# Attention of a four-stage kernel: the layer norm and the maxima in another order on VectorE, the maxima's transfer on ScalarE, the first score pass and the last projection on TensorE

## Chip, cores and metric

One core of one Trainium2 chip. The metric is the device time of the whole kernel in microseconds, a median of several runs. A core has five engines with queues of their own, each worked off in program order: TensorE (matmuls), VectorE, ScalarE, GpSimd and SyncE (SP, which issues most DMAs here). They meet at semaphores.

## The reference, cut to what matters

The kernel computes two transformer layers for 32 sequences of 256 tokens of width 128: attention, a mixture of experts, a state-space layer and a channel mix. Only the first, attention, is touched:

```python
q_blhd = jnp.einsum('bld,dhk->blhk', x_bld, Wq)
latent_bll = jnp.einsum('bld,dc->blc', x_bld, Wkv_down)
k_blhd = jnp.einsum('blc,chk->blhk', latent_bll, Wk_up)
v_blhd = jnp.einsum('blc,chk->blhk', latent_bll, Wv_up)
attn = jnp.einsum('bqhd,bkhd->bhqk', q_blhd, k_blhd) / jnp.sqrt(jnp.asarray(HD, dtype=x_bld.dtype))
attn = jax.nn.softmax(jnp.where(mask, attn, neg_inf), axis=-1)
y_blhd = jnp.einsum('bhqk,bkhd->bqhd', attn, v_blhd)
return jnp.einsum('bqhd,hdo->bqo', y_blhd, Wout)
...
h = _layernorm(x, axis=-1) * (1 + ca) + sa
x = x + ga * _L0_attn_ref(h, L0_attn_Wq, L0_attn_Wkv_down, L0_attn_Wk_up, L0_attn_Wv_up, L0_attn_Wout)
```

There are 16 heads of 64, a latent of width 32, and a causal mask.

## The kernel before

Attention goes through the 32 sequences one by one; a step works on sequence n and, beside it, on the next two. The 16 heads go in 8 pairs (p) and 4 groups (g, two pairs each). Each engine's order is written out by hand in a function `step(n, par, left)`: a loop of 15 rounds runs it twice a round for n = 0 to 29 (`left=2`), then once for n = 30 (`left=1`: no sequence n+2) and once for n = 31 (`left=0`).

What a sequence goes through, by the names in the code (line numbers are those of the profile):

- The layer norm, two steps ahead. TensorE: `mean` (279) and `var` (284) into the PSUM tile `psM`. VectorE: `center` (567) and `normalize` (572, 574: `xc` times `rstd`, then scaled and shifted into `H`). ScalarE: `square` (468) and `inv_std` (472, 474), which gives `rstd`.
- Queries and latent. TensorE: `query` for two halves of the heads (311), `latent` (290), `latent_tokens` (297). ScalarE copies the high parts (`query_hi` 485, `latent_hi` 478), VectorE the low ones (`query_lo` 590, `latent_lo` 580). SP moves each half of the queries into `Q` by twelve DMAs (448).
- The maxima, one step ahead. TensorE: a score pass `scores(n+1, ., p)` for each pair into `psS` (325 to 332). VectorE: `maximum` (595, 598) reads `psS`; there is one `psS`, so score pass p waits for the maximum of pair p-1 (320). After pair 7: `max_split` (604, 607) on VectorE, `max_t` (377) on TensorE, `max_copy` on ScalarE (489), which issues a DMA to DRAM at once (491, "the transfer out"). `max_move` (495, 496) waits for that DMA and issues the one that puts the negated maxima into two rows of `Q` ("the transfer in").
- Attention itself. TensorE: `scores_t(n, ., p)` (341, 343), the transposed scores less the maxima, into `psT`; pair 0 waits for the transfer in (338). ScalarE: `softmax_exp` (502), GpSimd: the causal mask (554). TensorE: `values` of a group (358) into `psC`, with the denominators; ScalarE: `inv_den` (506, 508), their reciprocals; VectorE: `context` (612); TensorE: `project` (369), four groups into `psY`; VectorE: `residual` (617) adds to `X`.

So in a step TensorE's queue holds, for each pair, a score pass of the next sequence and the transposed scores of this one, with values, projections and the layer norm's and queries' matmuls between them. At its end stand `values(n, 3)`, `project(n, 2)`, `latent_tokens(n+2)`, `mean(n+3)` and `project(n, 3)`.

Of the kernel before, what the change touches and what calls it, by code (L numbers as in the profile page):

```python
# [25 lines left out]
GROUPS = HEADS // 4  # L26
# [132 lines left out]
def attention(nc, w, S):  # L159
# [10 lines left out]
    with ExitStack() as ctx:  # L170
# [101 lines left out]
        with nc.Block() as block:  # L272

            @block.tensor
            def _(pe):
                def mean(n, first=False):
                    if not first:
                        pe.wait_ge(lat_lo, n)
                    nc.tensor.matmul(psM[:, 0:SEQ], S.meanw[:], S.X[:, ds(n * SEQ, SEQ)],
                                     start=True, stop=True).then_inc(mean_done, 1)  # L280
# [118 lines left out]
                max_t(0)  # L399
                pe.wait_ge(nm_done, 1)  # L400
                mean(2)
                def step(n, par, left=2):


                    for p in range(PAIRS):
                        if p < 4 and left:
                            scores(n + 1, 1 - par, p)
                        scores_t(n, par, p)
                        if p == 1 and left == 2:
                            var(n + 2)  # L410
                        if p == 3 and left == 2:
                            query(n + 2, par, 0)
                        if p == 5:
                            project(n, 0)
                        if p >= 2 and p % 2 == 0:
                            values(n, par, p // 2 - 1)
                        if 3 <= p < 7 and left:
                            scores(n + 1, 1 - par, p + 1)
                    if left == 2:
                        query(n + 2, par, 1)  # L420
                    if left:
                        max_t(n + 1)
                    project(n, 1)
                    if left == 2:
                        latent(n + 2, par)
                    values(n, par, GROUPS - 1)
                    project(n, 2)
                    if left == 2:
                        latent_tokens(n + 2, par)
                        mean(n + 3)  # L430
                    project(n, 3)

                pe.wait_ge(S.loaded_x[1], 16)
# [30 lines left out]
            @block.scalar  # L464
            def _(act):
                def square(n):
                    act.wait_ge(xc_done, n + 1)
                    nc.scalar.activation(sq[:], xc[:], ACT.Square).then_inc(sq_done, 1)

                def inv_std(n):  # L470
                    act.wait_ge(var_done, n + 1)
                    nc.scalar.activation(lnv[:], psM[:, 0:SEQ], ACT.Ln, bias=S.eps[:, 0:1]).then_inc(lnv_done, 1)
                    act.wait_ge(lnv_done, n + 1)
                    nc.scalar.activation(rstd[:], lnv[:], ACT.Exp, scale=-0.5).then_inc(rstd_done, 1)

                def latent_hi(n, par):
                    act.wait_ge(lat_done, n + 1)
                    nc.scalar.copy(lat[0:3 * LD, par, :, :],
                                   psM[0:3 * LD, 0:SEQ].unsqueeze(1).broadcast_to([3 * LD, 2, SEQ])).then_inc(lat_hi, 1)

                def query_hi(t, half, first=False):
                    act.wait_ge(q_done, t * 2 + (half + 1))
                    if not first:
                        act.wait_ge(q_moved[half], t * Q_MOVE)
                    nc.scalar.copy(Qh[:, half, :, :], psQ[:, :].rearrange("p (h q) -> p h q", h=2)).then_inc(q_hi, 1)

                def max_copy(n):
                    act.wait_ge(mt_done, n + 1)
                    nc.scalar.copy(nm[:], psM[0:2 * HEADS, 0:SEQ]).then_inc(nm_done, 1)
                    act.wait_ge(nm_done, n + 1)  # L490
                    act.dma_start(nm_dram.rearrange("a h q -> (a h) q"), nm[:].bitcast(F32)).then_inc(nm_out, 16)

                def max_move(t, par):

                    act.wait_ge(nm_out, t * 16 + 16)
                    act.dma_start(Q[3 * LD:3 * LD + 2, par, :, :].bitcast(F32), nm_dram).then_inc(nm_moved, 16)

                def softmax_exp(n, p):
                    act.wait_ge(st_done, n * PAIRS + (p + 1))
                    if p % 2 == 0:  # L500
                        act.wait_ge(pv_done, n * GROUPS + (p // 2 - 1 + PV0))
                    nc.scalar.activation(prob[:, p % 4, :], psT[:, 0:768], ACT.Exp).then_inc(exp_done, 1)  # L502

                def inv_den(n, g):
                    act.wait_ge(pv_done, n * GROUPS + (g + 1 + PV0))
                    nc.scalar.activation(lden[:], psC[:, SEQ:512], ACT.Ln).then_inc(lden_done, 1)  # L506
                    act.wait_ge(lden_done, n * GROUPS + (g + 1))
                    nc.scalar.activation(rden[:], lden[:], ACT.Exp, scale=-1.0).then_inc(rden_done, 1)

                nc.scalar.preload_act_table_set("natural_log_exp_and_others")  # L510
                for n in range(2):
                    square(n)
                    inv_std(n)
                    latent_hi(n, n)
                    for half in range(2):
                        query_hi(n, half, first=(n == 0))
                max_copy(0)
                max_move(0, 0)

                nc.scalar.copy(S.spare[:, 4:5], S.eps[:, 0:1]).then_inc(exp_done, EXP0)  # L520
                def step(n, par, left=2):
                    for p in range(PAIRS):
                        if p >= 3 and p % 2 == 1:
                            inv_den(n, (p - 3) // 2)
                        if p == 1 and left == 2:
                            square(n + 2)
                        softmax_exp(n, p)
                        if p == 1 and left == 2:
                            inv_std(n + 2)
                        if p == 3 and left == 2:  # L530
                            query_hi(n + 2, 0)
                    if left:
                        max_copy(n + 1)
                    if left == 2:

                        query_hi(n + 2, 1)
                        latent_hi(n + 2, par)
                    inv_den(n, GROUPS - 1)
                    if left:
                        max_move(n + 1, 1 - par)  # L540

                with nc.scalar.Fori(0, NSEQ // 2 - 1) as j:
                    for par in range(2):
                        step(j * 2 + par, par)
                step(NSEQ - 2, 0, left=1)
                step(NSEQ - 1, 1, left=0)
                act.wait_ge(nm_moved, NSEQ * NM_MOVE)

# [15 lines left out]
            def _(dve):  # L564
# [45 lines left out]
                def context(n, g):  # L610
                    dve.wait_ge(rden_done, n * GROUPS + (g + 1))
                    nc.vector.tensor_tensor(cn[:, g, :], psC[:, 0:SEQ], rden[:], ALU.mult).then_inc(ctx_done, 1)  # L612
# [19 lines left out]
                for p in range(PAIRS):  # L632
# [5 lines left out]
                    if p == 2:  # L638
                        latent_copy(1, 1)
                max_split(0)  # L640
                def step(n, par, left=2):
                    for p in range(PAIRS):
                        if p == 5:
                            context(n, 1)
                        for pair in BESIDE[p]:
                            if left:
                                maximum(n + 1, pair)
                            if pair == 0 and left == 2:
                                center(n + 2)
                            if pair == 3:  # L650
                                context(n, 0)
                        if p == 1 and left == 2:
                            normalize(n + 2, par)
                        if p == 3 and left == 2:
                            query_lo(n + 2, 0)
                        if p == 6 and left:
                            max_split(n + 1)
                        if p == 7:
                            context(n, 2)
                    if left == 2:  # L660
                        query_lo(n + 2, 1)
                        latent_lo(n + 2, par)
                        latent_copy(n + 2, par)
                    context(n, GROUPS - 1)
                    residual(n)

                with nc.vector.Fori(0, NSEQ // 2 - 1) as j:
# [1785 lines left out]
```

## Time and profile before

| | us |
|---|---|
| median of 3 runs | 2104.63 (2104.46 to 2108.76) |
| the profiled execution, its own time | 2101.58 |
| its span, first to last instruction | 2099.8 |
| TensorE busy | 1714.4 (82%) |
| VectorE busy | 1453.4 (69%) |
| ScalarE busy | 1268.8 (60%) |
| GpSimd busy | 710.9 (34%) |
| end of the first attention step to end of the thirtieth | 693.38 |

Attention fills the first two fifths of the span, to about 837 us. A row of the timeline reads: start and duration in us, engine, line, operation, the tile written and the tiles read, size, and in brackets how long the engine was idle before and what released it. PE is TensorE (PEld its weight loads), DVE VectorE, ACT ScalarE, ACTq and SPq the DMAs that ScalarE and SP issue. The ends of matmuls are modelled, and back-to-back matmuls overlap, so the distance from start to start tells more than a duration.

### The profile page before, as it was taken

The page shows a single profiled execution, that of the slowest core. Times are in us where ns is not written, and L with a number is a line of the kernel's source. Part 1 is how long each engine was busy: PE and PEld are TensorE (multiplying, and loading weights), DVE is VectorE, ACT ScalarE, POOL GpSimd, SP SyncE. Part 2 cuts the span into 40 slices and gives each one's busy share as a digit, 9 for nine tenths or more (in the row PEclk, how much of TensorE's full clock was granted, in tenths as well). Part 3 has the DMA queues.
Part 4 walks back from the last instruction along what each step waited for, and adds up shares of the span by engine and source line. Part 5 has one row for each costly group of instructions (what it writes and reads, how often), then busy time and mean ns, then how long its engine had stood idle before and what let it go on. Part 6 is the DMA issues. An engine that isn't in the chain of part 4 may idle for free. (4 is left out here: it accounts for less than half of the span.)

```text
span 2099.8 us, 34964 instructions
## 1 busy us (share of the span) xinstructions
PE 1714.4 (82%) x10299; PEld 1039.5 (50%) x10299; DVE 1453.4 (69%) x2845; ACT 1268.8 (60%) x2117; POOL 710.9 (34%) x827
## 2 busy tenths in 40 slices
PE   6799999999999997667629999657888888888777
PEld 4566666666666664344417777532333333333232
DVE  3455555555555553577766777437999999999788
ACT  2355555555555554566637777327777777776688
POOL 0122212222122222255555777324334334333122
PEclk9799999999999999788859999877999999999899
DMA  6222222222222230311142333420000000000001
GB/s 223 68 63 69 71 67 71 65 67 71 69 71 65 66 72 20 52 41 40 39 90 79 98 94 95 135 68 1 1 0 1 1 1 1 0 1 1 0 35 45
DMA packets 124348, 111.17 MB, mean 53 GB/s; under 512 B 26224, under 2 KB 116400, under 8 KB 123568
## 3 DMA queue, kind: packets, MB, share of 16 engines
q1 hardware_dynamic: 110560, 88.04, 16.8%
q0 software_dynamic: 9216, 19.02, 2.8%
q10 hardware_dynamic: 4496, 3.36, 0.8%
q14 instruction: 61, 0.50, 0.1%
q8 instruction: 15, 0.25, 0.0%
HBM read 31.51 MB, written 28.51 MB: 29 GB/s over the span
## 5 line engine op out<-in xcount | busy, mean ns | idle before, releaser
L554 POOL TENSOR_SCALAR_AFFINE_SELECT prob<-prob 128x512 f32<-128x512 f32 x256 | 163.4, 638 | 653.5 <-ACT prob L502 653.5
L502 ACT ACTIVATE prob<-psT 128x768 f32<-128x768 f32 x256 | 207.5, 811 | 230.2 <-PE psT L343 228.9
L2072 DVE TENSOR_TENSOR_SCAN K_s<-A_s,psD_s 128x514 f32<-128x514 f32 x262 | 319.1, 1218 | 23.0 <-ACT A_s L1920 21.1
L1800 PE MATMUL psY_s<-M_s,diag 128*128 128x512 f32 x520 | 267.4, 596 | 0.0
L595 DVE TENSOR_REDUCE mx<-psS 128x2 f32<-128x256 f32 x256 | 108.4, 423 | 179.2 <-PE psS L328 178.1
L1786 PE MATMUL psC_s<-Ch,sel_s 128*128 128x512 f32 x262 | 147.5, 564 | 88.2 <-DVE M_s L2080 83.5
L1333 POOL DMA_INDIRECT rows_out<-yr_b,slot_b x160 | 163.0, 1019 | 85.4 <-issue 50.7
L1920 ACT ACTIVATE A_s<-dtx,negA 128x512 f32<-128x512 f32 x264 | 181.0, 711 | 0.2
L1786 PEld LDWEIGHTS psC_s<-Ch,sel_s 128*128 128x128 f32 x262 | 49.5, 189 | 265.5 <-DVE M_s L2080 261.7
L598 DVE TENSOR_REDUCE mx<-psS 128x2 f32<-128x512 f32 x256 | 174.3, 681 | 0.0
L2080 DVE TENSOR_TENSOR M_s<-K_s,psC_s 128x512 f32<-128x512 f32 x261 | 172.6, 661 | 0.0
L1081 POOL DMA_INDIRECT rows_in<-HT_m,idx_m x128 | 129.4, 1011 | 116.5 <-DVE HT_m L1187 80.0
L341 PE MATMUL psT<-Q,lat 128*128 128x512 f32 x256 | 124.6, 487 | 18.0 <-DMA Q<-nm_dram 13.2
L325 PE MATMUL psS<-lat,Q 128*128 128x256 f32 x256 | 104.2, 407 | 27.6 <-DVE mx L598 21.5
L358 PE MATMUL psC<-prob,lat_tok 128*32 128x256 f32 (+1 forms) x2048 | 110.4, 333 | 2.7 <-POOL prob L554 1.9
L1800 PEld LDWEIGHTS psY_s<-M_s,diag 128*128 128x128 f32 x520 | 99.2, 191 | 22.2 <-issue 10.1
L331 PE MATMUL psS<-lat,Q 128*128 128x256 f32 x256 | 108.4, 424 | 0.0
L358 PE MATMUL psC<-prob,ones 128*32 128x256 f32 (+1 forms) x2048 | 107.4, 327 | 0.0
L506 ACT ACTIVATE lden<-psC 128x256 f32<-128x256 f32 x128 | 49.0, 383 | 90.2 <-PE psC L358 90.2
L325 PEld LDWEIGHTS psS<-lat,Q 128*128 128x128 f32 x256 | 48.7, 190 | 89.7 <-DVE mx L598 64.1
L369 PE MATMUL psY<-cn,wvo 128*128 128x256 f32 x256 | 82.8, 405 | 9.4 <-DVE cn L612 9.4
L328 PE MATMUL psS<-mask_s,identb 128*128 128x384 bf16 x256 | 88.2, 345 | 0.0
(383 smaller groups left out, 4254.0 us busy)
## 6 DMA issues: line engine op xcount, KB each, us to landing
Q<-Qh SPq DMA_DIRECT2D x512, 64.0 KB, 2.0
Q<-Ql SPq DMA_DIRECT2D x256, 64.0 KB, 2.0
rows_b<-rows_in SPq DMA_DIRECT2D x44, 260.0 KB, 2.8
routed<-rows_out SPq DMA_DIRECT2D x16, 512.0 KB, 4.7
out<-X SPq DMA_DIRECT2D x16, 256.0 KB, 2.0
X<-in_x SPq DMA_DIRECT2D x1, 3584.0 KB, 16.5
rows_out<-yr_b,slot_b POOLq DMA_INDIRECT x160, 2.4
rows_in<-tails SPq DMA_DIRECT2D x8, 256.0 KB, 6.3
```

The source lines that it names most:

```text
L325: nc.tensor.matmul(psS[:, 0:SEQ], late[0], lat[:, par, 0, :], start=True, stop=False)
L358: last = nc.tensor.matmul(psC[LD * q:LD * (q + 1), first:off + SEQ], lat_tok[:, par, kb, :] if off == 0 else ones[:], weights[:, 0:2, k, : ...
L502: nc.scalar.activation(prob[:, p % 4, :], psT[:, 0:768], ACT.Exp).then_inc(exp_done, 1)
L554: nc.gpsimd.affine_select(out=near, in_=near, compare_op=ALU.is_ge, fill=zero, base=0, pattern=[[0, 2], [0, 2], [1, P]], channel_multiplier=-1
L598: nc.vector.tensor_reduce(mx[:, 1, 2 * p:2 * p + 2], psS[:, :].rearrange("p (h q) -> p h q", h=2)[:, :, 0:SEQ], AX, ALU.max).then_inc(max_ ...
L1081: nc.gpsimd.indirect_dma_start(rows_in[:, :], bass.IndirectOffsetOnAxis(ap=idx[:, t % 4, k, s:s + 1], axis=0), HT[:, t % 4, k, s, :], None ...
L1333: nc.gpsimd.indirect_dma_start(rows_out[:, :], bass.IndirectOffsetOnAxis(ap=slot[:, b % 4, s:s + 1], axis=0), yr[:, b % 2, s, :], None).th ...
L1786: nc.tensor.matmul(psC[:, k % 2, :], sel[:, k, :], Ch[:, par, :], start=True, stop=True).then_inc(cb_done, 1)
L1800: nc.tensor.matmul(psY[:, par, :], diag[:, k, :], M[:, k % 4, :], start=(k == 0), stop=(k == NST - 1)).then_inc(acc_done, 1)
L1920: nc.scalar.activation(A[:, k % ADEEP, :, 1:ROW], dtx[:, par, :, 1:ROW], ACT.Exp, scale=negA[:, k:k + 1]).then_inc(a_done, 1)
L2072: nc.vector.tensor_tensor_scan(K[:, k % 4, :, :].rearrange("p s t -> p (s t)"), A[:, k % ADEEP, :, :].rearrange("p s t -> p (s t)"), steps ...
L2080: nc.vector.tensor_tensor(M[:, k % 4, :].rearrange("p (s t) -> p s t", s=SPT), K[:, k % 4, :, 1:ROW], psC[:, k % 2, :].rearrange("p (s t) ...
```

## The change

Four places in the program, all in attention. VectorE's `normalize(n+2)` goes from pair 1 to pair 2 of the step, behind the maximum of pair 2. Score pass 0 of the next step goes into the step before, between the mean and the last projection, and its maximum between the last context and the residual; both are done once ahead of the loop for the first step. ScalarE's `max_move` goes ahead of the last `inv_den`. No instruction is added or removed.

```diff
                 mean(2)
+                scores(1, 1, 0)
                 def step(n, par, left=2):
                     for p in range(PAIRS):
-                        if p < 4 and left:
+                        if 1 <= p < 4 and left:
                             scores(n + 1, 1 - par, p)
...
                         mean(n + 3)
+                        scores(n + 2, par, 0)
                     project(n, 3)
...
-                    inv_den(n, GROUPS - 1)
                     if left:
                         max_move(n + 1, 1 - par)
+                    inv_den(n, GROUPS - 1)
...
                 max_split(0)
+                maximum(1, 0)
                 def step(n, par, left=2):
...
                         for pair in BESIDE[p]:
-                            if left:
+                            if left and pair > 0:
                                 maximum(n + 1, pair)
...
-                        if p == 1 and left == 2:
+                        if p == 2 and left == 2:
                             normalize(n + 2, par)
...
                     context(n, GROUPS - 1)
+                    if left == 2:
+                        maximum(n + 2, 0)
                     residual(n)
```

VectorE in the middle of a step, before: the maximum of pair 1 (its two reductions into `mx`), the layer norm, the maximum of pair 2 (line numbers of the changed kernel are two to five higher).

```order
L595 TENSOR_REDUCE mx<-psS 128x2
L598 TENSOR_REDUCE mx<-psS 128x2
L572 TENSOR_TENSOR xc<-xc,rstd 128x256
L574 ISA
L574 TENSOR_SCALAR H<-xc,mod 128x256
L594 REGISTER_ALU
L595 TENSOR_REDUCE mx<-psS 128x2
L598 TENSOR_REDUCE mx<-psS 128x2
```

The same place now:

```order
L597 TENSOR_REDUCE mx<-psS 128x2
L600 TENSOR_REDUCE mx<-psS 128x2
L596 REGISTER_ALU
L597 TENSOR_REDUCE mx<-psS 128x2
L600 TENSOR_REDUCE mx<-psS 128x2
L574 TENSOR_TENSOR xc<-xc,rstd 128x256
L576 ISA
L576 TENSOR_SCALAR H<-xc,mod 128x256
```

The two rows of the layer norm have moved behind the maximum of pair 2.

TensorE at the seam between two steps (`psQ<-wlat,H` is `latent_tokens`, `psM<-X,meanw` the mean, `psS` a score pass, `psY` the last projection, `psT` the first transposed scores; the ISA rows are waits), before:

```order
L297 MATMUL psQ<-wlat,H 128x32 x2
L279 ISA
L279 MATMUL psM<-X,meanw 128x256
L368 REGISTER_ALU
L369 MATMUL psY<-cn,wvo 128x256
L318 ISA
L320 REGISTER_ALU
L325 MATMUL psS<-lat,Q 128x256
L326 MATMUL psS<-lat,Q 128x128
L327 MATMUL psS<-lat,Q 128x128
L328 MATMUL psS<-mask_s,identb 128x384
L331 MATMUL psS<-lat,Q 128x256
```

And now:

```order
L318 ISA
L320 REGISTER_ALU
L325 MATMUL psS<-lat,Q 128x256
L326 MATMUL psS<-lat,Q 128x128
L327 MATMUL psS<-lat,Q 128x128
L328 MATMUL psS<-mask_s,identb 128x384
L331 MATMUL psS<-lat,Q 128x256
L332 MATMUL psS<-mask_s,identb 128x128
L368 REGISTER_ALU
L369 MATMUL psY<-cn,wvo 128x256
L338 ISA
L341 MATMUL psT<-Q,lat 128x2x2x128
```

Score pass 0 stands right behind the mean, and the last projection, with its wait for the last context, between it and the first transposed scores.

ScalarE at the end of a step (`lat` is the latent's copy, `lden` and `rden` the last reciprocal, the row with DMA the transfer in), before:

```order
L478 CAST lat<-psM 96x512
L505 REGISTER_ALU
L506 ACTIVATE lden<-psC 128x256
L508 ACTIVATE rden<-lden 128x256
L495 ISA
L496 DMA Q<-nm_dram 2x4096
```

And now:

```order
L480 CAST lat<-psM 96x512
L497 ISA
L498 DMA Q<-nm_dram 2x4096
L507 REGISTER_ALU
L508 ACTIVATE lden<-psC 128x256
L510 ACTIVATE rden<-lden 128x256
```

The transfer in, with its wait for the transfer out, stands ahead of the last reciprocal.

## Rows read from the trace of the kernel before

**Rows 1.** Stretches of time: length, then busy time (instructions) of TensorE to GpSimd, clock, DMA.

```profile
98.80:792.18 693.38, 649.60 (x6383) 444.18 (x6382) 396.76 (x871) 370.76 (x667) 148.09 (x232) 1.00 0.29 69
```

**Rows 2.** Waits in attention, 98 to 838 us: total, times, longest.

```profile
PE psS L325 <- DVE mx L598: 18.1, 43, 0.6
...
PE psT L341 <- DMA Q<-nm_dram: 8.3, 25, 1.1
```

**Rows 3.** Timeline, middle of a step: start, duration, operation, idle before and releaser.

```profile
317.86 0.39 PE L325 MATMUL psS<-lat,Q 128*128 128x256 f32 x1
...
319.23 0.86 PE L358 MATMUL psC<-prob,lat_tok 128*32 128x256 f32 x16
319.25 0.42 DVE L572 TENSOR_TENSOR xc<-xc,rstd 128x256 f32<-128x256 f32 x1 [1.44 <-ACT rstd L474]
...
319.86 0.42 DVE L574 TENSOR_SCALAR H<-xc,mod 128x256 f32<-128x256 f32 x1 [0.19 <-DVE xc L572]
...
320.52 0.68 DVE L598 TENSOR_REDUCE mx<-psS 128x2 f32<-128x512 f32 x1
...
321.26 0.39 PE L325 MATMUL psS<-lat,Q 128*128 128x256 f32 x1 [0.52 <-DVE mx L598]
```

**Rows 4.** Timeline, the step without a layer norm: values, score pass 3, transposed scores.

```profile
796.91 0.86 PE L358 MATMUL psC<-prob,lat_tok 128*32 128x256 f32 x16
...
798.35 0.39 PE L325 MATMUL psS<-lat,Q 128*128 128x256 f32 x1
...
799.08 0.48 PE L341 MATMUL psT<-Q,lat 128*128 128x512 f32 x1
```

**Rows 5.** Timeline, seam between two steps.

```profile
333.54 0.31 ACTq L491 DMA_DIRECT2D nm_dram<-nm  x1
...
334.50 0.58 ACT L478 CAST lat<-psM 96x512 fp32r<-96x512 f32 x1
...
336.32 0.24 ACTq L496 DMA_DIRECT2D Q<-nm_dram  x1
...
336.57 0.68 PE L279 MATMUL psM<-X,meanw 128*128 x2
...
337.03 0.42 DVE L612 TENSOR_TENSOR cn<-psC,rden 128x256 f32<-128x256 f32 x1
...
337.51 0.70 PE L369 MATMUL psY<-cn,wvo 128*128 128x256 f32 x2 [0.26 <-DVE cn L612]
...
337.86 0.47 PE L325 MATMUL psS<-lat,Q 128*128 128x256 f32 x1
...
339.17 0.50 PE L341 MATMUL psT<-Q,lat 128*128 128x512 f32 x1 [0.31 <-DMA Q<-nm_dram]
...
339.87 0.39 PE L325 MATMUL psS<-lat,Q 128*128 128x256 f32 x1
...
341.73 0.39 PE L325 MATMUL psS<-lat,Q 128*128 128x256 f32 x1
```

**Rows 6.** Landing times of line 491 (transfer out), then of line 448 (queries' moves).

```profile
DMA to landing us min/median/max: 1.4/1.5/2.3
...
DMA to landing us min/median/max: 2.0/2.0/3.1
```

**Rows 7.** Timeline: SP's last moves of either half, and score pass 4.

```profile
332.63 0.60 SPq L448 DMA_DIRECT2D Q<-Ql  x1
...
342.99 0.60 SPq L448 DMA_DIRECT2D Q<-Ql  x1
...
346.96 0.47 PE L325 MATMUL psS<-lat,Q 128*128 128x256 f32 x1
```

**Rows 8.** Timeline, the first step: SP's loads, transfer in, its user.

```profile
67.61 1.94 SPq L455 DMA_DIRECT2D rbias<-in_rbias  x4
...
69.68 0.48 ACTq L496 DMA_DIRECT2D Q<-nm_dram  x1
...
74.77 0.79 PE L341 MATMUL psT<-Q,lat 128*128 128x512 f32 x1 [4.93 <-DMA Q<-nm_dram]
```

## The prediction

> **What bounds the kernel now.** I read the table of stretches first. From the end of the first attention step to the end of the thirtieth, 693.38 us hold 29 steps, 23.91 us each, and TensorE is busy for 649.60 of them at granted clock 1.00, the 2.4 GHz level; VectorE has 396.76 and ScalarE 370.76 [rows 1]. So attention is bound by TensorE's queue in program order, and the only time an order can win there is TensorE's idle time: 43.78 us, 1.51 us a step. Then I read the waits, to see who owns that idle time: matmuls of a score pass waited 18.1 us for VectorE's maxima, and the first transposed scores of a step 8.3 us for the DMA that brings the maxima back into Q [rows 2]. Then the timeline of one step, to see where the two stand. There are two places, and the change touches just these.
>
> Place one, inside the step. The values of group 0 start at 319.23, and the next matmul, score pass 3, starts at 321.26 after 0.52 us idle, released by the maximum of pair 2 [rows 3]. Its scores had been issued at 317.86. VectorE was held by the layer norm: it stood in front of that maximum, ran at 319.25 and 319.86 (after 1.44 us of waiting for ScalarE's rstd), and only then did the maximum end, at 320.52 + 0.68 = 321.20 [rows 3].
>
> Place two, the seam between two steps. Mean at 336.57; then 0.26 us idle until VectorE has the last context (337.03 + 0.42 = 337.45); last projection at 337.51; score pass 0 at 337.86; then 0.31 us idle until the maxima's transfer lands; first transposed scores at 339.17 [rows 5]. ScalarE issued that transfer at 336.32, behind the last reciprocal of the denominators, though the transfer out that it needs had been issued at 333.54 [rows 5] and such transfers take 1.5 us [rows 6].
>
> **The change part by part.** Nothing is added or removed; instructions change places.
>
> *Layer norm behind the maximum of pair 2.* Without the norm in front, that maximum starts when its scores are there. From one score pass to the next that waits for its maximum is 341.73 - 339.87 = 1.86 us [rows 5], so the maximum permits score pass 3 at 317.86 + 1.86 = 319.72, long before TensorE is through with the values. What is late next is TensorE itself. How soon it issues score pass 3 after the values is shown by the last step that has score passes, which is the only one without a layer norm: 798.35 - 796.91 = 1.44 us [rows 4], with no wait. Now it is 321.26 - 319.23 = 2.03 us [rows 3]. Gain 0.59 us. The moved norm runs after the maximum, from about 319.7 to 320.7 (0.42 + 0.19 + 0.42 us, rstd being there since 319.25). Queued behind it is the maximum of pair 3, whose scores come at 319.23 + 1.44 + about 0.8 = 321.4: cover 0.7 us. The query projection that reads H comes later still on TensorE, after score pass 3 and its transposed scores. The norm runs in 30 steps; the first lies ahead of the stretch of [rows 1], and I leave it out: 29 x 0.59 = 17.1 us.
>
> *Score pass 0 ahead of the last projection, its maximum ahead of the residual.* Score pass 0 can follow the mean at once. It waits for queries and for the latent of its sequence and for the eighth maximum of the step; all of them are complete by then: the last move of these queries was issued at 332.63 and landed 2.0 us later [rows 6, 7], the latent's second half is VectorE work that precedes the last context at 337.03 [rows 5], and the eighth maximum precedes the maxima's transfer. Its start: at the latest when the mean's 0.68 us are over, 337.25; at the earliest 0.35 us after its start, as score pass 0 follows the projection today, 336.92 [rows 5]. I take 337.1, 0.75 us earlier than 337.86. A score pass holds TensorE for 799.08 - 798.35 = 0.73 us [rows 4]: the projection starts at 337.83, with its context ready since 337.45. The 0.26 us wait is gone, covered by the score pass, and the projection itself needs some 0.35 to 0.5 us: TensorE is ready for the first transposed scores at 338.2 to 338.35. On VectorE the maximum of pair 0 ends in time for score pass 1 at 337.1 + 1.86 = 338.96, against 339.87 now; the residual behind it slides by some 0.4 us, and its next reader is a projection in the middle of the next step.
>
> *The maxima's transfer ahead of the last reciprocal.* ScalarE's latent copy ends at 334.50 + 0.58 = 335.08 [rows 5]; the transfer out lands at 333.54 + 1.5 = 335.04 [rows 5, 6]. So the transfer in is issued at about 335.1 instead of 336.32, and with 339.17 - 336.32 = 2.85 us from issue to its user [rows 5] it serves TensorE at 337.95, before TensorE is ready (338.2 to 338.35). Behind its wait on ScalarE stands the last reciprocal, whose values end only at about 335.7; cover 0.6 us. On the DMA engines it now stands in front of the next queries' moves from SP instead of among them.
>
> So the first transposed scores start at about 338.3 instead of 339.17: 0.87 us. This passes on. From them to score pass 2, by way of the exponential, it takes 341.73 - 339.17 = 2.56 us [rows 5]: 338.3 + 2.56 = 340.86. Through the maxima it is 337.1 + 2 x 1.86 = 340.82. Both give about 0.87 against 341.73. There are 30 such seams: 30 x 0.87 = 26.1 us. The bounds: 0.5, if the transfer or the projection eats 0.35 of it, and 1.0, if the mean yields at the earliest time.
>
> **Sum.** 17.1 + 26.1 = 43.2 us. That is about the whole idle time of [rows 1]; it can be since a gap also costs the overlap that back-to-back matmuls have. The profiled execution took 2101.58 us, 3 below the median 2104.63 of the runs; 2101.58 - 43.2 = 2058.4, and for the median 2104.63 - 43.2 = 2061.4.
>
> **The rivals.**
> *A transfer ends last after all.* Two are near. The transfer out took up to 2.3 us somewhere in the program [rows 6]; then the one in is issued at 335.85 and serves at 338.7, and a seam yields 0.47: 17.1 + 14.1 = 31 us, 2073. And the moves of the queries' second half, the last issued by SP at 342.99 and landed 2.0 us later at 344.99, are needed by score pass 4 at 346.96 [rows 7]; that comes 0.59 + 0.87 earlier now, 345.50: 0.5 us of room are left of 2.0. A landing of 3.1 us, the longest seen [rows 6], would take 0.6 us back in every step: 18 us, 2079. For it: the room is small. Against: median and minimum are both 2.0.
> The Trainium skill, page "SBUF — State Buffer", section "The DMA setup-cost knee", says that every transfer pays a roughly fixed 2 us whatever its bytes. This trace does not agree for the transfer out, which landed 1.5 us after its issue; by the page the transfer in would serve at 338.4, next to TensorE's own time, and the sum would lose at most 3 us.
>
> *Only one of the two places pays.* If rstd came late, the norm would stand in front of the maximum of pair 3 with its wait as it now stands in front of pair 2: place one moves and gains nothing, 2078.5. Against: 0.7 us of cover. If another wait fills the seam, only 17 us remain, 2087.5.
>
> *Slower.* In the first step the transfer in was issued at 69.68 and its user started at 74.77, 5.1 us, 4.93 of them idle on TensorE, with SP issuing loads around it [rows 8]. If issuing it next to the start of SP's twelve moves did this each time, the first transposed scores would start at 335.1 + 5.1 = 340.2, 1.03 later than now; less 0.59, 0.44 us lost 30 times: 2118. It decides from 4.66 us on. Against: today it is issued among these moves and takes 2.85.
>
> *Nothing changes*, if the idle time moves as a whole to a place that I don't see; nothing in the rows speaks for it.
>
> **How the numbers follow.** Forecast 0.77 (2055 to 2072); a transfer ends last 0.09 (2070 to 2079); one place only 0.06 (2078 to 2088); nothing 0.03; slower 0.05. The range 2055 to 2077 leaves out less than 2 in 10. A measurement can tell about 0.2%, 4.2 us, from no change: faster 0.92, same 0.03, slower 0.05.
>
> **What would show it.** Right: score pass 3 starts 1.44 us after the values, with no wait for the maximum; steps of about 22.45 us; the transfer in issued 1.5 to 1.6 us after the transfer out; no wait of a projection for the last context; the first transposed scores within 0.5 us of the last projection. Wrong: a wait of score pass 4 for a DMA, the first transposed scores still waiting for theirs, ScalarE's last reciprocal late, or a step above 23 us.

## The result

The changed kernel takes 2052.61 us (median of 4 runs, 2050.49 to 2053.57) where the kernel before, timed beside it, takes 2106.70 us: a ratio of 0.9745 (95% interval 0.9733 to 0.9758), 54 us less. Beside later runs of the kernel before, the changed kernel came to 0.9763, 0.9737 and 0.9755. The forecast was faster by 43 us, 2061 us, with a range of 2055 to 2077: the direction and the two places were right, the size too small, and the time lies below the range.

The stretch of 29 steps, to set beside [rows 1]; columns as there.

```profile
97.91:741.94 644.03, 632.02 (x6382) 445.87 (x6380) 407.05 (x871) 371.35 (x667) 147.79 (x232) 1.00 0.31 74
```

It lasts 644.03 us instead of 693.38: a step is 22.21 us instead of 23.91. TensorE's idle time in it has gone from 43.78 us to 12.01; the clock is 1.00 in both. So 49.35 us were won in the stretch. The first step won 0.9 and the last two 2.2 more, by when the first and the last residual start (97.91 and 783.87 now, 98.80 and 836.26 before): 52.4 us in attention. The stages behind attention, which the change does not touch, took 1263.06 us in the profiled execution of before and 1266.05 in that of after, so the two profiled executions differ by 49.5 us; the medians differ by 54.1.

The middle of a step of the changed kernel, to set beside [rows 3]; the lines of VectorE and ScalarE are two higher. Columns: start, duration, engine, line, operation.

```profile
322.12 0.38 PE L325 MATMUL psS<-lat,Q 128*128 128x256 f32 x1
...
323.23 0.68 DVE L600 TENSOR_REDUCE mx<-psS 128x2 f32<-128x512 f32 x1
323.46 0.86 PE L358 MATMUL psC<-prob,lat_tok 128*32 128x256 f32 x16
323.83 0.41 DVE L574 TENSOR_TENSOR xc<-xc,rstd 128x256 f32<-128x256 f32 x1
...
324.44 0.64 POOL L556 TENSOR_SCALAR_AFFINE_SELECT prob<-prob 128x512 f32<-128x512 f32 x1 [1.11 <-ACT prob L504]
324.44 0.78 DVE L576 TENSOR_SCALAR H<-xc,mod 128x256 f32<-128x256 f32 x1 [0.19 <-DVE xc L574]
324.90 0.39 PE L325 MATMUL psS<-lat,Q 128*128 128x256 f32 x1
```

The maximum of pair 2 ends at 323.91, a microsecond before it is wanted; score pass 3 follows the values after 324.90 - 323.46 = 1.44 us, with no wait. It was 2.03.

The seam of the changed kernel, to set beside [rows 5].

```profile
314.98 0.31 ACTq L493 DMA_DIRECT2D nm_dram<-nm  x1
...
316.45 0.23 ACTq L498 DMA_DIRECT2D Q<-nm_dram  x1
...
318.00 0.68 PE L279 MATMUL psM<-X,meanw 128*128 x2
318.33 0.47 PE L325 MATMUL psS<-lat,Q 128*128 128x256 f32 x1
318.46 0.42 DVE L614 TENSOR_TENSOR cn<-psC,rden 128x256 f32<-128x256 f32 x1
319.18 0.65 PE L369 MATMUL psY<-cn,wvo 128*128 128x256 f32 x2
...
319.48 0.58 PE L341 MATMUL psT<-Q,lat 128*128 128x512 f32 x1
319.53 0.68 DVE L600 TENSOR_REDUCE mx<-psS 128x2 f32<-128x512 f32 x1
320.13 0.48 DVE L619 SCALAR_TENSOR_TENSOR X<-psY,mod,X 128x256 f32 x1
320.27 0.39 PE L325 MATMUL psS<-lat,Q 128*128 128x256 f32 x1
...
322.12 0.38 PE L325 MATMUL psS<-lat,Q 128*128 128x256 f32 x1
```

The transfer in is issued 1.47 us after the transfer out, the last projection waits for nothing, the first transposed scores follow 0.30 us behind it, and from the mean to score pass 2 it takes 322.12 - 318.00 = 4.12 us. Before it was 341.73 - 336.57 = 5.16 us [rows 5].

### The profile page after: what moved, and what is told of

It is laid out like the page before. It is cut to its first block and busy times, and to the rows that moved or that the text cites. A ratio compares the mean times of both kernels' runs of the same rounds, so it can differ in the third digit from the quotient of the medians.

```text
span 2050.4 us, 34979 instructions
## 1 busy us (share of the span) xinstructions
PE 1694.2 (83%) x10299; PEld 1039.1 (51%) x10299; DVE 1463.9 (71%) x2845; ACT 1269.0 (62%) x2117; POOL 710.9 (35%) x827
## 5 line engine op out<-in xcount | busy, mean ns | idle before, releaser
L358 PEld LDWEIGHTS psC<-prob,lat_tok 128*32 128x32 f32 x2048 | 54.1, 109 | 61.4 <-issue 35.8
```

The lines of the kernel that those rows point to most:

```text
L358: last = nc.tensor.matmul(psC[LD * q:LD * (q + 1), first:off + SEQ], lat_tok[:, par, kb, :] if off == 0 else ones[:], weights[:, 0:2, k, : ...
```

## The experiments

**One place at a time.** The first kernel moves only the layer norm.

```diff
-                        if p == 1 and left == 2:
+                        if p == 2 and left == 2:
                             normalize(n + 2, par)
```

> Only the layer norm is moved; the seam is as before. Theory A (the two places add up, each is TensorE's own idle time): score pass 3 starts 1.44 us after the values instead of 2.03, 29 to 30 times 0.59 = 17 to 18 us less than before, about 2089 us, steps of 23.3 us. Theory B (the norm's wait comes back elsewhere, as a late query or a late maximum of pair 3): 2100 to 2107 us. The norm's second operation should again last about 0.78 us instead of 0.41, since it meets GpSimd's mask as in the changed kernel.

Measured: 2089.54 us against 2104.89, 0.9917 (0.9897 to 0.9937), 15 us less. The stretch of 29 steps:

```profile
100.25:778.05 677.80, 645.00 (x6383) 444.28 (x6382) 407.32 (x870) 370.92 (x667) 148.19 (x232) 1.00 0.29 70
```

23.37 us a step, 0.54 less than before. Theory A holds but for a tenth. In place one score pass 3 follows the values by 1.44 us in every step, the whole 0.59 us; the seam, unchanged in its order, gives 0.05 of it back, as the values of group 0 start 6.63 us after the mean instead of 6.58 (averages over 29 seams).

The fourth kernel is its complement: the whole seam, with the layer norm in its old place.

```diff
-                        if p == 2 and left == 2:
+                        if p == 1 and left == 2:
                             normalize(n + 2, par)
```

(against the changed kernel)

> Both parts of the seam, the norm in its old place. Theory A: 30 seams of 1.12 us and 3 us in the first and the last two steps, 36 us, 2070 us; with the layer norm's 17.5 us that makes the whole of the change, 54 us. If the 11 us by which the prediction fell short came from an interplay of norm and seam, this kernel would stand near the predicted 26 us, 2080 us.

Measured: 2069.91 us, 0.9819 (0.9800 to 0.9838), 35 us less.

```profile
100.72:761.60 660.88, 634.08 (x6381) 445.35 (x6380) 396.05 (x872) 371.35 (x667) 147.82 (x232) 1.00 0.30 72
```

22.79 us a step, 1.12 less than before. The two places add up: 0.54 + 1.12 = 1.66 of the 1.70 us that the whole change wins in a step. The shortfall of the prediction is thus in the seam, for which it had 0.87; an interplay makes 0.04 at most.

**The seam taken apart.** The second kernel has score pass 0 and its maximum early, but the transfer in and the norm in their old places (the edit is against the changed kernel).

```diff
+                    inv_den(n, GROUPS - 1)
                     if left:
                         max_move(n + 1, 1 - par)
-                    inv_den(n, GROUPS - 1)
...
-                        if p == 2 and left == 2:
+                        if p == 1 and left == 2:
```

> Score pass 0 and its maximum are early, as in the changed kernel, but the transfer in stands behind the last reciprocal and the norm in its old place. Theory A (at the seam two chains end within some tenths of each other, the maxima through VectorE and the transfer, so that either part alone gives next to nothing): the first transposed scores still start about 2.85 us after an issue that has not moved, nothing in an even-to-odd seam, 0 to 0.3 us in a loop-back seam, 2102 to 2107 us. Theory B (the order on TensorE and VectorE pays by itself): 30 x 1.1 = 33 us, 2074 us.

Measured: 2102.18 us, 0.9977 (0.9966 to 0.9988), 3 us less; 23.86 us a step. The third kernel is the kernel before with only the transfer in early (the edit is against the kernel before).

```diff
-                    inv_den(n, GROUPS - 1)
                     if left:
                         max_move(n + 1, 1 - par)
+                    inv_den(n, GROUPS - 1)
```

> Only the transfer in is early; score pass 0, its maximum and the norm stand as before. Theory A: the first transposed scores start 0.5 us earlier, but score pass 1 waits for a maximum that still stands behind the residual, so score pass 2 starts as before: 0 to 0.17 us a seam, 2102 to 2107 us. Theory B (the transfer is what the seam waits for): 30 x 0.5 = 15 us, 2092 us.

Measured: 2099.96 us, 0.9971 (0.9953 to 0.9988), 5 us less; 23.74 us a step. Apart, the two parts of the seam win 3 and 5 us, hardly more than a measurement can tell; together they win 35. Two seams show why, set beside the seam of [rows 5]. They are followed to the values of group 0, for which TensorE needs both the first transposed scores, by way of two exponentials, and the first score passes, which stand ahead of them in its queue. In the seam of [rows 5] the values started 6.50 us after the mean:

```profile
343.07 0.86 PE L358 MATMUL psC<-prob,lat_tok 128*32 128x256 f32 x16
```

With the early score pass alone, in the seam with the median wait:

```profile
383.05 0.68 PE L279 MATMUL psM<-X,meanw 128*128 x2
383.38 0.47 PE L325 MATMUL psS<-lat,Q 128*128 128x256 f32 x1
...
384.22 0.65 PE L369 MATMUL psY<-cn,wvo 128*128 128x256 f32 x2
385.70 0.50 PE L341 MATMUL psT<-Q,lat 128*128 128x512 f32 x1 [0.83 <-DMA Q<-nm_dram]
...
387.30 0.50 PE L341 MATMUL psT<-Q,lat 128*128 128x512 f32 x1 [0.32 <-ACT prob L504]
...
388.00 0.47 PE L325 MATMUL psS<-lat,Q 128*128 128x256 f32 x1
...
389.61 0.86 PE L358 MATMUL psC<-prob,lat_tok 128*32 128x256 f32 x16 [0.17 <-POOL prob L556]
```

Score pass 0 and the projection are done early, and TensorE then waits for the transfer, which was issued as late as before: in all thirty seams, 0.40 to 1.18 us. The first transposed scores start 385.70 - 383.05 = 2.65 us after the mean, as before (2.66, the median of all seams). Score pass 2 is earlier, at 4.95 us, but that is of no use: the next transposed scores wait for ScalarE's exponential, the values for the mask behind it, and they start after 6.56 us. With the early transfer alone:

```profile
333.69 0.68 PE L279 MATMUL psM<-X,meanw 128*128 x2
...
334.62 0.70 PE L369 MATMUL psY<-cn,wvo 128*128 128x256 f32 x2 [0.26 <-DVE cn L612]
334.97 0.47 PE L325 MATMUL psS<-lat,Q 128*128 128x256 f32 x1
335.52 0.48 DVE L617 SCALAR_TENSOR_TENSOR X<-psY,mod,X 128x256 f32 x1 [0.95 <-PE psY L369]
335.79 0.48 PE L341 MATMUL psT<-Q,lat 128*128 128x512 f32 x1
...
336.99 0.39 PE L325 MATMUL psS<-lat,Q 128*128 128x256 f32 x1 [0.60 <-DVE mx L598]
...
338.84 0.38 PE L325 MATMUL psS<-lat,Q 128*128 128x256 f32 x1
...
340.09 0.86 PE L358 MATMUL psC<-prob,lat_tok 128*32 128x256 f32 x16
```

The first transposed scores start 0.5 us earlier, as expected, and it is lost at once: score pass 1 waits for a maximum that stands behind the residual, and score pass 2 starts 338.84 - 333.69 = 5.15 us after the mean, as before, and the values after 6.40. Two chains cross the seam, one through the transfer and one through the maxima. On average over 29 seams the values start 6.58 us after the mean in the kernel before, 6.54 when the transfer alone holds them (second kernel), 6.50 when the maxima alone do (third kernel), and 5.46 with both parts (fourth kernel). On average the chains end within a tenth of each other, and a step gets shorter by much only when both do.

The fifth kernel is the changed kernel with one exchange on VectorE: the maximum of pair 0 stands behind the residual again.

```diff
                     context(n, GROUPS - 1)
-                    if left == 2:
-                        maximum(n + 2, 0)
                     residual(n)
+                    if left == 2:
+                        maximum(n + 2, 0)
```

> The changed kernel with one row exchanged on VectorE: the maximum of pair 0 stands behind the residual again (the score pass itself stays early). Theory A (VectorE's order is the part that lets the seam's two chains both move): the residual waits for the last projection, 1.18 + 0.89 us after the mean's start, then 0.48 us, then the maximum's 1.02: score pass 1 starts 3.6 us after the mean instead of 2.27, as late as in the kernel before (3.3 to 3.5). The whole seam's gain is lost, 30 x 1.1 to 1.3 us: 2086 to 2092 us, no better than the layer norm alone (2089.5). Theory B (only TensorE's order counts, the residual is short): 0.48 us a seam, 2067 us.

Measured: 2090.77 us against 2104.59, 0.9943 (0.9922 to 0.9965), steps of 23.33 us. That is no better than the layer norm alone (23.37): one maximum on VectorE in the wrong place costs the whole gain of the seam. The place:

```profile
328.82 0.68 PE L279 MATMUL psM<-X,meanw 128*128 x2
...
330.29 0.58 PE L341 MATMUL psT<-Q,lat 128*128 128x512 f32 x1
330.83 0.48 DVE L619 SCALAR_TENSOR_TENSOR X<-psY,mod,X 128x256 f32 x1 [1.13 <-PE psY L369]
...
332.30 0.38 PE L325 MATMUL psS<-lat,Q 128*128 128x256 f32 x1 [1.32 <-DVE mx L600]
```

VectorE waits 1.13 us for the last projection while score pass 0 lies ready in PSUM, and TensorE then waits 1.32 us for its maximum.

**Is there more to be had?** The sixth kernel is the changed kernel with TensorE's waits around the maxima's transposition filled by the projections of groups 0 to 2, and the second half of the queries brought forward.

```diff
-                        if p == 5:
-                            project(n, 0)
+                        if p == 5 and left == 2:
+                            query(n + 2, par, 1)
...
-                    if left == 2:
-                        query(n + 2, par, 1)
+                    project(n, 0)
+                    project(n, 1)
                     if left:
                         max_t(n + 1)
-                    project(n, 1)
+                    project(n, 2)
                     if left == 2:
                         latent(n + 2, par)
                     values(n, par, GROUPS - 1)
-                    project(n, 2)
...
+                    if left == 2:
+                        query_hi(n + 2, 1)
                     if left:
                         max_copy(n + 1)
                     if left == 2:
-                        query_hi(n + 2, 1)
                         latent_hi(n + 2, par)
```

> From the changed kernel on: the second half of the queries takes the place of the first projection behind the transposed scores of pair 5, the projections of groups 0 to 2 go around the maxima's transposition where TensorE waits for VectorE and ScalarE, and ScalarE copies the second half of the queries right after the last exponential. If TensorE's queue is still the bound, the projection that leaves the end of the step, 0.4 to 0.5 us, is gained 30 times: 2040 us. If the chain from the last maximum through both transfers to the first transposed scores is now within 0.2 us of TensorE, as its issue 338.65 + 2.85 against 341.71 in the changed kernel suggests, 0.2 us a step at most: 2047 us; and 2053 or more if ScalarE's copy delays the maxima's.

Measured: 2056.75 us, 0.9769 (0.9741 to 0.9797), steps of 22.28 us: no better than the changed kernel. That is the time of the expectation's last case but not its cause, since from the maxima's transposition to the transfer out it is 0.82 us on average, as in the changed kernel. Its waits in attention (total, times, longest):

```profile
PE psT L341 <- ACT prob L503: 11.1, 27, 1.1
PE psT L341 <- DMA Q<-nm_dram: 6.7, 19, 0.6
```

The transfer ends last again, in 19 steps: its user starts 2.6 to 3.5 us after its issue. The copy of the queries, now ahead, also starts SP's moves 1.2 us ahead of the transfer in; in the changed kernel they start 0.3 us behind it. The seventh kernel lets them start behind it (the edit is against the sixth).

```diff
                     if left == 2:
-                        latent_tokens(n + 2, par)
                         mean(n + 3)
                         scores(n + 2, par, 0)
+                        latent_tokens(n + 2, par)
...
-                        query_lo(n + 2, 1)
                         latent_lo(n + 2, par)
-                        latent_copy(n + 2, par)
+                        query_lo(n + 2, 1)
                     context(n, GROUPS - 1)
                     if left == 2:
                         maximum(n + 2, 0)
+                        latent_copy(n + 2, par)
```

> The kernel with the filled window, with the queries' second half moved after the transfer in: VectorE takes the latent's low part first, the queries' low part behind it, and the latent's tokens go behind score pass 0 on TensorE. In the filled window's kernel the first transposed scores waited for the transfer in, 2.7 to 3.4 us after its issue, with SP's moves issued 1.2 us ahead of it. Theory A (those moves hold the transfer up): with the transfer ahead of them it serves in 2.5 to 2.9 us, the wait goes, steps of 21.7 to 21.9 us instead of 22.2, 2038 to 2045 us. Theory B (the transfer's own time is the bound, whatever moves beside it): its user still waits, 2048 to 2057 us.

Measured: 2061.81 us against 2106.81, 0.9793 (0.9777 to 0.9810), slower than the changed kernel beside it: its four runs, 2059.54 to 2064.02, all lie above that kernel's, 2054.31 to 2056.71, though the intervals of the ratios just touch (0.9763, 0.9746 to 0.9779).

> The changed kernel once more, to stand beside the kernel with the later moves: about 2053 us, steps of 22.20 us.

The changed kernel gave 2055.48 us and steps of 22.20 us. The seventh kernel's waits:

```profile
PE psT L341 <- ACT prob L503: 13.7, 34, 1.1
...
PE psS L325 <- DMA Q<-Ql: 3.7, 14, 1.0
PE psT L341 <- DMA Q<-nm_dram: 0.9, 3, 0.3
```

SP's moves now start 1.4 us behind the transfer in. Its user starts at most 3.05 us after its issue in 29 of 30 seams, where in the sixth kernel it was later than that in 18, and the wait for it falls from 6.7 to 0.9 us. So the transfer did get faster, as theory A says; that the moves had held it up fits this, but the seventh kernel also has the latent's tokens elsewhere on TensorE. Now score pass 4 waits for those moves in 14 steps; it stands 2.3 us behind score pass 3 on average, where it was 1.85 in the sixth and in the changed kernel. This is the rival that the prediction priced: the moves were near, and now they end last. Neither theory's time came out; the room that one DMA gave up the other lacked.

The ninth kernel moves a single projection of the changed kernel and no DMA.

```diff
                     project(n, 1)
+                    project(n, 2)
                     if left == 2:
                         latent(n + 2, par)
                     values(n, par, GROUPS - 1)
-                    project(n, 2)
```

> The changed kernel with one more row moved on TensorE: the projection of group 2 goes ahead of the latent, into TensorE's wait for ScalarE's copy of the maxima (0.3 us), instead of behind the last values. If TensorE's queue alone is the bound, the step loses the 0.54 us from this projection to the next matmul, 16 us: 2037 to 2039 us. If one of the two transfers ends last first (in the changed kernel the last move of the queries lands at 346.58 + 2.0 = 348.58, 0.37 us ahead of score pass 4; the kernel with the later moves waited there), 0 to 0.35 us a step: 2043 to 2055 us.

> The changed kernel once more, beside the kernel with the projection moved: 2052 to 2056 us.

Measured: 2047.58 us against 2054.09 for the changed kernel beside it, with intervals that overlap (0.9687 to 0.9746 and 0.9709 to 0.9765). So both were run again, in more runs.

> The kernel with the projection of group 2 ahead of the latent, again, in more runs: its steps of 21.95 us against 22.20 should make 7 us less than the changed kernel beside it, a ratio to the kernel before that is 0.0035 lower; if the 6.5 us of the first runs were chance, no difference.

> The changed kernel beside it: a ratio of 0.974 to 0.976 to the kernel before.

Measured: 2048.99 us, 0.9722 (0.9708 to 0.9735), and 2055.89 us, 0.9755 (0.9740 to 0.9769): 7 us less, with intervals apart. The stretch with the projection moved, in the second of its profiled executions:

```profile
100.63:736.76 636.13, 626.57 (x6382) 445.71 (x6380) 407.16 (x872) 371.19 (x667) 147.79 (x232) 1.00 0.31 75
```

21.94 us a step, 0.26 less. Of the 0.54 us that leave the end of the step half is won. From the transfer out to the mean it is 2.70 us instead of 3.02 in every step, 0.32 less: by one seam of either kernel (means at 317.94 and 318.00), the projection takes 0.17 us in its new place and the latent's tokens 0.11 more. Another 0.05 is lost behind the mean: the first transposed scores start 1.47 to 1.70 us after it instead of about 1.5, and 13 times the weight load ahead of them waits for the transfer in. This kernel is the fastest of all.

| kernel | median us | ratio to before | us a step |
|---|---|---|---|
| before | 2106.70 | 1 | 23.91 |
| layer norm alone | 2089.54 | 0.9917 | 23.37 |
| early score pass and maximum alone | 2102.18 | 0.9977 | 23.86 |
| early transfer alone | 2099.96 | 0.9971 | 23.74 |
| whole seam | 2069.91 | 0.9819 | 22.79 |
| changed, maximum behind the residual | 2090.77 | 0.9943 | 23.33 |
| changed | 2052.61 | 0.9745 | 22.21 |
| window filled, queries earlier | 2056.75 | 0.9769 | 22.28 |
| the same, moves behind the transfer | 2061.81 | 0.9793 | 22.44 |
| changed, one projection earlier | 2048.99 | 0.9722 | 21.94 |

## Why the prediction was right and where it was wrong

*What bounds the kernel: right.* TensorE's idle time was what could be won. 31.8 of its 43.8 us went; the other 17.6 of the 49.35 us came off its busy time (649.60 to 632.02 us, for the same matmuls at the same clock), which fits the overlap lost at each gap, as the sum supposed.

*The layer norm: right.* 1.44 us from values to score pass 3, no wait, and the maximum of pair 3 ready in time, though the cover was smaller than worked out: H ended at 325.22 instead of about 324.9, because its second operation took 0.78 us. The next maximum began at 325.67. Alone it won 0.54 us a step against 0.59; beside the new seam the 0.59 came in full (1.44 instead of 2.03 us).

*The seam: the mechanism right, the term mis-sized.* Each mechanism named came out: the transfer in issued 1.47 us after the transfer out and in time for TensorE, the wait for the last context gone, the maximum in time, both chains shorter by nearly the same. The term was 0.87 us and measured 1.12 (the whole seam alone). The step of the prediction that failed is this size, and first of all the start of score pass 0. It was put between the earliest, 0.35 us after the mean's start, and the latest, the end of the mean's modelled duration, and the middle was taken, 337.1. The earliest was the true one: 0.33 us. The starts of rows tell more than their modelled ends, and the choice did not follow that. That is 0.20 us earlier, of which 0.07 is lost again, since score pass 1 follows after 1.93 us instead of 1.86; so it makes 0.13 of the missing 0.25 (4.12 us from mean to score pass 2 instead of the 4.25 that 340.82 stands for). Another 0.04 is the sum's own: its two chains gave 340.86 and 340.82, so 0.87 and 0.91, and it counted the smaller.

The rest is that one seam was priced and thirty were counted. From the mean to the values of group 0 the seam of [rows 5] takes 343.07 - 336.57 = 6.50 us; the 29 seams of the kernel before take 6.41 to 6.80, on average 6.58, since the wait for the transfer in differs from one to the next, and since those where the loop goes round, nearly every second, need longer, 6.65 against 6.52 on average. The mean in one of these:

```profile
312.54 0.68 PE L279 MATMUL psM<-X,meanw 128*128 x2
```

From it to the values, which start at 319.23 [rows 3], it is 6.69 us, and to score pass 2 (317.86) 5.32, where the seam of [rows 5] has 5.16. In the changed kernel score pass 2 starts 4.11 or 4.12 us after the mean in all thirty seams, and the values 5.46 on average, with or without the loop going round. That is the last 0.08, 2.4 us over thirty seams, and the 0.25 is accounted for. Why the loop costs nothing there is not shown; in the kernel before its branch stood between the last projection, which waited, and score pass 0, in the changed one behind a projection that does not wait.

Outside the seam's term there is what was left out: the first step and the last two won 3.0 us by their residuals, where the sum had 0.87 for the one seam outside the stretch.

*The range.* Its lower end came from a seam of about 1.0 us. The prediction's own early start, 336.92, carried through the maxima gives 336.92 + 2 x 1.86 = 340.64, a seam of 1.09, and with the 0.08 of the other seams 1.17: 17.1 + 30 x 1.17 = 52 us, or 2052. The range was narrower than its own unknowns.

*The rivals.* No transfer ended last: in the changed kernel the matmuls of line 341 waited for theirs 0.3 us in all, instead of 8.3 [rows 2]. But how near the rival stood is shown by the sixth and seventh kernels: in the sixth the transfer in ends last in many steps, in the seventh the queries' moves. The transfer in was not slowed as in the first step [rows 8]: its user started about 3.0 us after its issue, without a wait. By the Trainium skill's page "SBUF — State Buffer" (section "The DMA setup-cost knee"), the transfer out should have taken some 2 us. In the changed kernel it landed after 1.4 to 1.8 us, median 1.5, so the measurement again differs from the page, and it decides. "Only one of the two places" was wrong for norm and seam, which add up, but it was right one level down, where the prediction did not look: within the seam neither part alone wins more than 5 us.

## What to carry to other kernels

When two chains cross a boundary and end close to each other, shortening one alone is worth nearly nothing: price them together, and expect single experiments to show little (3 and 5 us here) where the pair shows much (35). Compare seams at the place where the chains meet, not at a row of one of them. Work out when a matmul's successor starts from start-to-start distances, and price several seams of a loop, among them one where it goes round. When two operations share one buffer, put the instruction that frees it ahead of anything on its engine that waits for the same producer's later work: one residual in front of one maximum cost 38 us here.

## What the runs showed of the hardware

The layer norm's second operation (VectorE, 128x256, from SBUF to SBUF) takes nearly twice as long in its new place. By line, durations in ns min/median/max, kernel before and then changed kernel:

```profile
L574 DVE TENSOR_SCALAR H<-xc,mod x32: 411/414/417, 30.4 to 773.6; 128x256 f32<-128x256 f32 x32
```

```profile
L576 DVE TENSOR_SCALAR H<-xc,mod x32: 411/783/804, 30.0 to 724.1; 128x256 f32<-128x256 f32 x32
```

In the changed kernel it starts in the same hundredth of a microsecond as GpSimd's mask (324.44, above), whose own 0.64 us do not change; in the layer norm alone its median is 786, in the whole seam, with the norm in its old place, 414. Over the profiles of all fourteen runs the two go together without exception: the 295 of these operations that start within 32 ns of a mask's start take 773 to 814 ns and end 143 to 148 ns behind the mask; the other 153 take 411 to 418. Where the operation starts about 0.2 us into a mask (35 times, 29 of them in the early score pass alone), it keeps its time and the mask takes 682 to 722 ns instead of 637. That the two hold each other up is what this suggests; no run removed the mask to try it. It cost nothing here, since VectorE has 0.45 us to spare behind it.

The transfer in, 32 KB, does not take the same time in each step. With the early score pass alone, where its user waited for it in all thirty seams, the user started 2.47 to 3.27 us after the issue, with SP's moves begun about 1.0 us ahead of it. That the moves make the difference from seam to seam is not shown.
